# Shifted column tables, and edge features of layer 1 loaded in two pieces per group

## What was changed

The columns of a group are stored with the gather's index of group g beside the place column of group g-1 (layer 0) or g-2 (layer 1), so that one load carries what the pipeline uses in the same slot; the table has two more groups, the load comes first in SyncE's order, and its waits change with it. During the sort, 49 DRAM-to-DRAM copies of 4096 rows (1 MB) put the edge features into `grouped_features`, with zero rows behind them; layer 1 always reads from there, at multiples of 128 edges, and the branch on whether the edges were sorted is gone. In layer 1, from group 76 (`TWO`) on, where a group spans at most two tiles, two loads of 8 and 7 chunks replace the eight loads; the second goes behind the first one's chunks that belong to the first tile, after the first has landed. Groups before 76 keep eight loads. The schedule computes the pieces' starts with a few small VectorE operations. ScalarE squares into `hotT` in place of a buffer of its own.

```diff
@@ -45,6 +45,8 @@
 BASE = 1 << 28
 LOW = (1 << 14) - 1
 PAD = BASE | (LOW << 14)
+COPIED = 4096
+assert COPIED * (TILES // 2) >= E > COPIED * (TILES // 2 - 1)
...
                 sp.wait_ge(dkey_made, 2)
                 flat = s.keys1.rearrange("r e -> (r e)")
-                whole = (E // P) * P
-                cut = whole - (EP - 1) * EC
-                sp.dma_start(flat[0:(EP - 1) * EC].rearrange("(p c) -> p c", c=EC),
-                             dkey[0:EP - 1, :]).then_inc(keys_out, 16)
-                sp.dma_start(flat[(EP - 1) * EC:whole].rearrange("(a c) -> a c", a=1),
-                             dkey[EP - 1:EP, 0:cut]).then_inc(keys_out, 16)
-                sp.dma_start(flat[whole:whole + 64].rearrange("(a c) -> a c", a=1),
-                             padkey[0:1, 0:64]).then_inc(keys_out, 16)
-                sp.dma_start(flat[whole + 64:whole + P].rearrange("(a c) -> a c", a=1),
-                             dkey[EP - 1:EP, cut:EC]).then_inc(keys_out, 16)
+                sp.dma_start(flat[0:E].rearrange("(p c) -> p c", c=EC), dkey[0:EP, :]).then_inc(keys_out, 16)
+                sp.dma_start(flat[E:E + 64].rearrange("(a c) -> a c", a=1), padkey[0:1, 0:64]).then_inc(keys_out, 16)
+                sp.wait_ge(no_features, 1)
+                sp.dma_start(s.grouped_features[E:E + G * P, :].rearrange("(p j) f -> p (j f)", j=G),
+                             blank[:, :]).then_inc(features_out, 16)
                 sp.dma_start(s.keys1[CHUNKS:STEPS, :], padkey[0:STEPS - CHUNKS, :]).then_inc(keys_out, 16)
                 for i in range(NG):
                     if i + 4 < NG:
                         load_x(i + 4)
+                    part = slice(i * COPIED, min(i * COPIED + COPIED, E))
+                    sp.dma_start(s.grouped_features[part, :], ins["edge_attr_64"][part, :]).then_inc(features_out, 16)
                     sp.wait_ge(ab_evac, i + 1)
                     full = 2 if i < NG - 1 else 1
                     out = s.bx[2 * i * P:(2 * i + full) * P, 0:D].rearrange("(t p) d -> p t d", p=P)
@@ -444,11 +444,12 @@
                 sp.dma_start(s.keys0.rearrange("(p c) e -> p (c e)", p=P),
                              keys[left].bitcast(I32)[:, :]).then_inc(keys_out, 16)
                 sp.wait_ge(x_copied, 16)
-                sp.wait_ge(keys_out, 16 * 6)
+                sp.wait_ge(keys_out, 16 * 4)
 
             @block.gpsimd
             def _(pool):
 
+                nc.gpsimd.memset(blank[:, :], 0.0).then_inc(no_features, 1)
                 pool.wait_ge(xT_made, NG - 4)
                 nc.gpsimd.memset(xs[:, (NG - 1) % 4, 1, :], 0.0).then_inc(x_pad, 1)
...
@@ -565,6 +566,7 @@
                 with sp.If(unsorted(sp, mybir.EngineType.SP)):
                     sp.dma_start(src_i[0:EP, :], ins["src"].rearrange("(p c) -> p c", c=EC)).then_inc(edges_in, 16)
                     sp.dma_start(dst_i[0:EP, :], ins["dst"].rearrange("(p c) -> p c", c=EC)).then_inc(edges_in, 16)
+                    sp.wait_ge(s.features_out, 16 * (TILES // 2 + 1))
                     sp.wait_ge(keyed, 4)
                     sp.dma_start(s.edge_key.rearrange("(p c) a -> p (c a)", c=EC), dst_i[0:EP, :]).then_inc(key_out, 16)
                     sp.wait_ge(key_out, 16)
...
         edge_i, chunk_x = one("edge_i", [BLOCKS, P], I16), one("chunk_x", [P, BLOCKS], F32)
+        chunk_row, in_last = one("chunk_row", [BLOCKS, 16, G], F32), one("in_last", [BLOCKS, 16, G], F32)
+        lasts, start = one("lasts", [BLOCKS, 16, 1], F32), one("start", [BLOCKS, 16, 1], F32)
+        pieces, parts_made = one("pieces_sb", [BLOCKS, 16, 3], I16), s.sem("parts_made")
...
@@ -739,10 +744,13 @@
                 sp.wait_ge(edges_made, 1)
                 sp.dma_start(s.edge_of.rearrange("a (b p) -> (a b) p", p=P), edge_i[:, :]).then_inc(stored[1], 16)
                 tiles_out(1)
+                sp.wait_ge(parts_made, 6)
+                sp.dma_start(s.pieces.rearrange("a (b n) -> (a b) n", b=BLOCKS),
+                             pieces.rearrange("b g k -> b (g k)")).then_inc(stored[1], 16)
                 columns_out(0)
                 columns_out(1)
                 for l in LAYERS:
-                    sp.wait_ge(stored[l], 16 * (6 + l))
+                    sp.wait_ge(stored[l], 16 * (6 + 2 * l))
 
             @block.gpsimd
...
@@ -831,6 +839,8 @@
                                   ALU.is_equal, ALU.mult).then_inc(setup, 1)
                 for l in LAYERS:
                     dve.memset(ended[l][:, :, 0:1], 0.0)
+                    dve.memset(columns[l][:, 0:2, 1, :], 0)
+                    dve.memset(columns[l][:, GROUPS:GROUPS + 2, :, :], 0).then_inc(made[l], 1)
                 dve.wait_ge(setup, 2)
                 dve.tensor_tensor(part_big[:, :], is_last[:, :], s.part_f[0:TILES, 0:1], ALU.add).then_inc(setup, 1)
...
@@ -963,8 +973,10 @@
                                              ALU.mult, ALU.add).then_inc(rows_made[l], 1)
                     dve.wait_ge(sided[l], quad + 1)
                     dve.wait_ge(counted_up[l], 1)
+                    dve.wait_ge(made[l], 1)
+                    behind = slice(groups.start + 1 + l, groups.stop + 1 + l)
                     dve.scalar_tensor_tensor(
-                        columns[l].bitcast(F32)[:, groups, 1, :],
+                        columns[l].bitcast(F32)[:, behind, 1, :],
                         counted[:, quad, 0:(e - b) * P].rearrange("p (g k) -> p g k", k=G), -float(P),
                         side[l][:, cut].rearrange("p (g k) -> p g k", k=G), ALU.mult, ALU.add).then_inc(made[l], 1)
                 end_tiles(0)
...
@@ -979,9 +991,22 @@
                 list_chunks(1)
                 split_keys(0, 1)
                 dve.wait_ge(chunk_up, 1)
-                dve.tensor_scalar(edge_i[:, :], chunk_turned, 2.0, float((E - P) // 64),
-                                  ALU.mult, ALU.min).then_inc(edges_made, 1)
+                dve.tensor_scalar(edge_i[:, :], chunk_turned, float(CHUNKS - 1), None, ALU.min).then_inc(edges_made, 1)
+                dve.tensor_copy(chunk_row[:, :, :],
+                                chunk_turned.rearrange("b (g k) -> b g k", k=G)).then_inc(parts_made, 1)
                 place_tiles(1)
+                dve.tensor_tensor(in_last[:, :, :], ne[1][:, :, :], mid[1][:, :, :], ALU.add).then_inc(parts_made, 1)
+                dve.wait_ge(parts_made, 2)
+                dve.reduce_sum(lasts[:, :, :], in_last[:, :, :], axis=mybir.AxisListType.X).then_inc(parts_made, 1)
+                dve.tensor_scalar(pieces[:, :, 0:1], chunk_row[:, :, 0:1], float(CHUNKS - 1), None, ALU.min)
+                dve.wait_ge(parts_made, 3)
+                dve.scalar_tensor_tensor(start[:, :, :], lasts[:, :, :], -1.0, chunk_row[:, :, G - 1:G],
+                                         ALU.mult, ALU.add).then_inc(parts_made, 1)
+                dve.tensor_scalar(pieces[:, :, 2:3], lasts[:, :, :], -1.0, float(G),
+                                  ALU.mult, ALU.add).then_inc(parts_made, 1)
+                dve.wait_ge(parts_made, 4)
+                dve.tensor_scalar(pieces[:, :, 1:2], start[:, :, :], 1.0, float(CHUNKS - 1),
+                                  ALU.add, ALU.min).then_inc(parts_made, 1)
                 for quad in range(2, len(quads)):
                     split_keys(0, quad)
...
@@ -1004,7 +1029,9 @@
             steps(o * R + q, q, o, most=most)
             nodes(o * R + q, q, o)
     body(0)
-    with engine.Fori(1, 4) as o:
+    for q in range(R):
+        steps(R + q, q, 1, early=True)
+    with engine.Fori(2, 4) as o:
         for q in range(R):
             steps(o * R + q, q, o, early=True)
...
@@ -1193,18 +1220,20 @@
                 sp.wait_ge(steps_in, 64)
 
                 def steps(g, q, o, early=False, most=0):
-                    if not has(g, 0) or not used(g, R):
-                        return
-
-                    sp.wait_ge(hotT_made, (o - 1) * R + q + 1)
-                    sp.sem_inc(sp_go, 1)
-                    load_spread(g, q)
-
-                    sp.wait_ge(hotw_made, (o - 1) * (2 * R) + 2 * q + 2)
-                    sp.sem_inc(sp_go, 1)
-                    sp.wait_ge(rows_in[q], o * (16 * G))
-                    sp.sem_inc(sp_go, 1)
-                    load_cols(g, q)
+                    if used(g, R) and (has(g, 0) or has(g, 1)):
+
+                        sp.wait_ge(rows_in[q], o * (16 * G))
+                        sp.sem_inc(sp_go, 1)
+
+                        if used(g, R + 1):
+                            sp.wait_ge(hotw_made, (o - 1) * (2 * R) + 2 * q)
+                            sp.sem_inc(sp_go, 1)
+                        load_cols(g, q)
+                    if used(g, R) and has(g, 0):
+
+                        sp.wait_ge(hotT_made, (o - 1) * R + q + 1)
+                        sp.sem_inc(sp_go, 1)
+                        load_spread(g, q)
 
                 def nodes(g, q, o):
...
@@ -1486,7 +1517,7 @@
                                               ALU.add).then_inc(added, 1)
```

(118 more changed lines are left out.)

## What the kernel has to compute

```python
# layer 0 (row = src, col = dst)
h = relu(x[row] @ W1[:d] + x[col] @ W1[d:] + b1)
mask = sigmoid(h @ W2 + b2)[:, 0]
w = mask / (segment_sum(mask, row)[row] + 1e-9)
agg = segment_sum(w[:, None] * x[col], row)
out = relu(where(deg > 0, 0.5 * x + 0.5 * agg, x) @ Wl + bl)
x = layernorm(x + out)
# layer 1
h = concat([x[src], x[dst], edge_features]) @ W1 + b1
h = relu(layernorm(h) * ln_g + ln_b)
messages = (h @ W2 + b2) * sigmoid(edge_features @ gate_w + gate_b)
agg = segment_sum(messages, dst)
x = layernorm(x + gru(agg, x))
```

## The kernel as it stood

| what | value |
|---|---|
| time, median of 3 runs | 4860.65 us (4860.25 to 4864.33) |
| profiled execution, time and span | 4861.63 us, 4859.8 us |
| busy: PE, DVE, ACT, POOL | 3206.7, 3755.2, 2377.1, 3216.5 us |
| granted TensorE clock, mean | 0.819 of full speed |
| 1500 to 2000 us (layer 0): gathers, DMA share, traffic | 400, 0.53, 148 GB/s |
| 3500 to 4000 us (layer 1): gathers, DMA share, traffic | 400, 0.47, 116 GB/s |
| 4000 to 4500 us (layer 1): gathers, DMA share, traffic | 399, 0.46, 115 GB/s |

### Profiler output for the unedited kernel

One profiled execution on the slowest core, in us unless ns is written; L12 is line 12 of the kernel. 1 busy time (PEld: TensorE's weight loads), 2 busy tenths in 40 slices (PEclk: granted clock), 3 DMA queues, 4 the chain that ended last, 5 costly groups with the idle time before them and its releaser, 6 DMA issues. The chain is left out here.

```text
span 4859.8 us, 103494 instructions
## 1 busy us (share of the span) xinstructions
PE 3206.7 (66%) x19890; PEld 2880.3 (59%) x19891; DVE 3755.2 (77%) x13966; ACT 2377.1 (49%) x6543; POOL 3216.5 (66%) x3375
## 2 busy tenths in 40 slices
PE   5452366665665666666665577787777778877776
PEld 4342255555555555555555567677777777777775
DVE  7999567766666666666666688999888888888887
ACT  1111123333433333343333456677777777777775
POOL 0000477777777777777776677777777777777774
PEclk9655577778778777778777788899999999999997
DMA  4100344555555555555554344444444444444442
GB/s 133 32 23 9 119 134 137 149 150 148 148 149 149 149 148 148 147 148 147 148 148 124 96 102 108 109 117 117 116 116 115 116 115 114 116 115 117 115 115 68
DMA packets 657335, 579.53 MB, mean 119 GB/s; under 512 B 382027, under 2 KB 522611, under 8 KB 656784
## 3 DMA queue, kind: packets, MB, share of 16 engines
q0 software_dynamic: 133952, 329.07, 25.5%
q1 hardware_dynamic: 523216, 248.61, 19.3%
HBM read 538.54 MB, written 45.05 MB: 120 GB/s over the span
## 5 line engine op out<-in xcount | busy, mean ns | idle before, releaser
L1778 POOL DMA_INDIRECT crows<-c,cols x1664 | 1608.2, 966 | 509.7 <-issue 474.1
L1249 POOL DMA_INDIRECT bxrows<-bx,cols x1664 | 1576.5, 947 | 508.4 <-issue 506.3
L1288 PE MATMUL pre<-near,hotT 128*128 x3328 | 608.9, 358 | 561.1 <-DVE h L1452 349.8
L1288 PEld LDWEIGHTS pre<-near,hotT 128*128 128x128 f32 x3328 | 561.9, 263 | 614.5 <-issue 613.8
L1830 PE MATMUL pre<-w1e,efT 128*128 128x129 f32 x3328 | 721.5, 302 | 153.6 <-issue 144.7
L1832 PE MATMUL pre<-near,hotT 128*128 x3328 | 700.1, 295 | 0.0
L1830 PEld LDWEIGHTS pre<-w1e,efT 128*128 128x128 f32 x3328 | 567.1, 214 | 186.2 <-issue 181.1
L1452 DVE TENSOR_TENSOR h<-pre,bxrows 128x512 f32<-128x512 f32 x416 | 268.0, 686 | 462.5 <-DMA bxrows<-bx,cols 456.7
L1488 DVE SCALAR_TENSOR_TENSOR hotw<-fixed,cols,mask 128x128 f32<-128x128 f32 x1664 | 472.9, 343 | 146.7 <-ACT mask L1381 146.5
L1832 PEld LDWEIGHTS pre<-near,hotT 128*128 128x128 f32 x3328 | 565.0, 213 | 0.0
L1298 PE MATMUL scattered<-bxrows,hotw 128*128 128x129 f32 x2688 | 456.6, 336 | 154.7 <-DVE hotw L1488 150.9
(11 more groups left out here) (272 smaller groups left out, 5556.1 us busy)
## 6 DMA issues: line engine op xcount, KB each, us to landing
spread<-place_rows SPq DMA_DIRECT2D x416, 256.0 KB
ef<-in_edge_attr SPq DMA_DIRECT2D x1664, 32.0 KB
bxrows<-bx,cols POOLq DMA_INDIRECT x1664
crows<-c,cols POOLq DMA_INDIRECT x1664
cols<-columns SPq DMA_DIRECT2D x416, 8.0 KB
x<-x_ SPq DMA_DIRECT2D x98, 64.0 KB
x_turned<-x1T SPq DMA_DIRECT2D x98, 64.0 KB
c<-c_rows SPq DMA_DIRECT2D x98, 64.0 KB
```

What stands on the lines that cost most here:

```text
L1249: pool.indirect_dma_start(out=bx[q][:, k, 0:2 * D], out_offset=None, in_=s.bx[:, :], in_offset=bass.IndirectOffsetOnAxis(ap=cols[q][:, 0, ...
L1288: last = nc.tensor.matmul(pre[:, k, :], hotT[par][:, k * P:(k + 1) * P], s.near[:, bass.ds(tiles[k], 1), :], start=True, stop=True)
L1778: pool.indirect_dma_start(out=crows[q][:, k, 0:D], out_offset=None, in_=s.c[:, :], in_offset=bass.IndirectOffsetOnAxis(ap=cols[q][:, 0, k: ...
```

## A guess before measuring

The prediction took POOL's gathers to set the pace in both layers. A sort delay of 22 us plus about 2 us of VectorE operations, less 3 us back from layer 1, gave 4881 us, range 4851 to 4925.

## Timing with the edit

Slower: a run takes 4.2% more time than it did.

The changed kernel takes 5068.55 us (median of 8 runs, 5061.11 to 5077.8) against 4862.95 us for the kernel before beside it: ratio 1.0421, 95% interval 1.041 to 1.0433, 206 us slower. The profiled execution spans 5057.6 us, 197.8 us more than before.

The account below looks back on a forecast made before the run.

Parts of the forecast that it names:

- POOL's gathers set the pace, and the loads act beside it, for a gain of 0 to 5 us: Both layers: gathers bound the time; earlier column tables, fewer feature loads, no branch and squaring in place give 0 to 5 us.
- Nearly twice the feature traffic costs nothing: Layer 1 from group 76: fetching 15 chunks for 8 works DMA harder, but layer 0 gathered at larger traffic; counted as nothing.
- The copy in the sort outlasts the slack and delays the sort by 22 us, and VectorE's added operations in the schedule take 2 us: Before the sort: 49 pieces on the SP queue start it 43 or 1 us later, 22 taken; schedule operations add about 2.
- The slack: Before the sort's first transpose: TensorE idle about 49 us until VectorE has the first keys, time that can hide the copy.
- The price of a piece: Copy during the sort: each 1 MB piece costs 5.1 us at 205 GB/s, or 3.4 us if the 0.67 share went to one.
- Earlier columns and fewer loads give back about 3 us: Layer 1: earlier column tables and two feature loads in place of eight; 3 us come back.
- The way to a faster kernel that the prediction priced, half of layer 1's 36 us: Copy stays in the slack and layer 1 loses half its 36 us of waits: 4843 us; chance of faster 0.12.

## Review

### Why the prediction was wrong

**The main cause of the loss.** The changed kernel takes 1.0421 of the time before (1.041 to 1.0433) because of where SyncE issues the second load of a group's features. SyncE's queue is one order of instructions: in the slot of group g it waits until ScalarE has made `hotT` of group g-2 (the one-hot matrix with which TensorE spreads the near rows), loads the place rows `spread`, and then issues the last piece of group g-1. TensorE can turn (transpose) the features of g-1 only when that piece has landed, in the round read from the trace 2.88 us after its issue, and ScalarE needs the turned features before it makes the next `hotT`. The eight loads of before stood ahead of that wait in the slot of their own group, so what they had to wait for was `hotT` of three groups back; the last piece waits for that of the group just before its own, and its landing became a link between neighbouring groups. One such round took 8.9 us and the one after it 12.9 us, as the work behind the late turn had been pushed back too; over 500 us it is 11.5 us per group for 10.0 us before. With the last piece issued ahead of that wait and nothing else changed, the kernel took 4860.27 us, 0.9988 of before (0.9974 to 1.0002). So the place of this one load of each group is the whole loss. In the other direction, in the kernel before, one of the eight 32 KB loads put behind the load of `spread` made 5228.84 us, with not a byte more. That run shows what the order alone can cost, but by another link: its SyncE queue did not wait for `hotT` at all, but 139.9 us in 500 us for `hotw` (the one-hot matrix that VectorE makes two groups behind), ahead of its load of columns.

**POOL's gathers set the pace, and the loads act beside it, for a gain of 0 to 5 us.** This step failed, and it alone puts the time outside the range: the term measured a loss of about 206 us. It held for the kernel before: 400 gathers in 500 us in both layers. It was carried over to a kernel with another order of SyncE's waits. The prediction costed the two loads by their number (fewer) and by their bytes (15 chunks for 8), and never asked which waits stand ahead of each in the queue. After the change POOL made 348 gathers from 4000 to 4500 us, and was idle in front of them for 73.2 us until a load of columns; but the columns were late since SyncE was, and SyncE was late since it waited 253.1 us for a `hotT` that itself waited for features behind this wait. (With the last piece moved ahead SyncE still waited 221.2 us there, and it cost nothing, as no features stood behind it.) Who is named last (POOL, for columns) was the end of the chain, not the cause: in the run with the last piece moved ahead the same tables were loaded the same way. Over the 132 groups from 76 on, the 197.8 us between the spans are 1.5 us each.

**Nearly twice the feature traffic costs nothing.** This was right at this pace. With the last piece moved ahead, 15 chunks per group were still fetched, the DMA share was 0.55 for 0.46 and the traffic 138 GB/s for 115 from 4000 to 4500 us, and the kernel was as fast as before.

**The copy in the sort outlasts the slack and delays the sort by 22 us, and VectorE's added operations in the schedule take 2 us.** This step failed too; both terms together measured about 1 us. The slack was sized well: in the kernel before TensorE was idle for 49 us before it first turned the sort's keys. The price of a piece was not. The prediction took 205 GB/s, at a DMA share of 0.67, from the stretch in which x was copied in rows of 512 bytes; the windows of 80 to 160 us, full of 1 MB pieces, moved 309 to 358 GB/s at a share of 0.96 to 1.01 (1.05 MB at 353 GB/s is about 3 us, an estimate). The last of the products made ahead of that turn was copied out at 168.6 us in place of 136.9 us, 31.7 us later, for 50 to 92 us in the forecast; 19 us of the slack were left, the keys were first turned 1.6 us later and layer 0's first gather started 1.1 us later. With the copy and the tables kept and eight loads for every group, the kernel took 4861.32 us, 0.999 of before (0.9976 to 1.0004). The packet counts up to 450 us fit the rate; before, then after:

```profile
DMA packets 41927, 23.80 MB, mean 53 GB/s; under 512 B 2073, under 2 KB 41408, under 8 KB 41912
DMA packets 43637, 75.27 MB, mean 167 GB/s; under 512 B 2871, under 2 KB 42206, under 8 KB 42838
```

Packets of 8 KB or more are 799 for 15, so 784 came with the 49 pieces, 16 for each. Their 51.2 MB make about 65 KB per packet: the pieces of contiguous rows did not travel row by row. That large packets are what made the rate was not tested.

**Earlier columns and fewer loads give back about 3 us.** Nothing that can be measured came back. With the last piece moved ahead, POOL's waits for columns are 1.9 us for 10.6 us, and the ratio's interval, 0.9974 to 1.0002, still holds 1; a gain of 3 us lies inside it, neither shown nor excluded. The way to a faster kernel that the prediction priced, half of layer 1's 36 us, lies outside it.

**Where the wait is spent.** SyncE's queue held the last piece back behind 253.1 us of waits for `hotT` in 500 us, though the piece itself needed only the first piece, while the DMA engines were busy for about half of the time (0.48). The Trainium skill, page "DMA: Bandwidth & Descriptors", section "Anatomy of one DMA — SWDGE (gpsimd) path", says that any wait on a semaphore happens on the sequencer that issues, before the transfer is dispatched. The trace agrees, here for loads that SyncE issues. The landings on the chains that were read are 2.88 and 3.12 us for 224 KB, and 2.64 us for 32 KB in the run with one load behind `spread`; so a load of a seventh of the bytes landed hardly earlier.

**What is left open.** The last piece was moved ahead of the wait for `hotT` and the load of `spread` together, so the two were not parted by a run; the trace puts 5.9 us per group on the wait and 0.34 us on the issue of `spread`. How the extra 1.5 us per group divide into SyncE's own instructions (1.5 us from the issue of `spread` to that of the piece), the landing and the work pushed behind the late turn was not measured apart. Nor was the copy's share of the 31.7 us in the sort: from 100 to 140 us TensorE's granted clock was 0.64 and 0.50 there, for 1.00 and 0.95 before.

### What to carry to other kernels

Before a load is moved or split in the order of an in-order issuing engine, list the waits that now stand ahead of it and ask what must have finished for its issue: if that is the work on the group just before the one it feeds, its landing time can become part of the pace, however few bytes it has. Cost a prefetch by how many groups lie between its issue and its use first, and by its bytes and instructions after that. When the engine that sets the pace begins to wait, follow the chain past the load that it waits for to what held that load's issuer.

### What the runs showed of the hardware that was not expected

- With DRAM-to-DRAM copies of contiguous 1 MB pieces under way (16 packets of about 65 KB each), the windows from 80 to 160 us moved 309 to 358 GB/s, with all 16 DMA engines busy (share 0.96 to 1.01), where the strided copy of x and what ran beside it had reached 205 GB/s at 0.67.
- TensorE's granted clock stood at 1.00 until 100 us in both kernels. After that the kernel before kept 0.95 to 1.00 up to 140 us with 121 and 100 matmuls per 20 us, and fell to 0.50 (1.2 GHz) when idle; the kernel with the copy fell to 0.64 and 0.50 from 100 us on, with TensorE shown busy for 18 to 20 of 20 us and 69 matmuls in them. So part of the later end of the products may be the clock's and not the transfers'.
  One window of the kernel before, one of the kernel after (start:end, length, busy of PE, PEld, DVE, ACT, POOL, PEclk, DMA share, GB/s):

```profile
100.00:120.00 20.00, 20.00 (x121) 15.81 (x120) 19.65 (x22) 7.67 (x26) 0.00 (x0) 1.00 0.39 113
120.00:140.00 20.00, 20.00 (x69) 15.75 (x69) 19.66 (x21) 4.56 (x15) 0.00 (x0) 0.50 1.01 353
```

- 480 KB of features per group, for 256 KB, left the gathers at 399 per 500 us (DMA share 0.55 for 0.46).
